# Token rows of the experts turned by DMA transposes, and weight tails copied by ScalarE

## The diff under test

The token rows of tiles 2 to 38 are turned by transposing DMA transfers from the SP queue, SBUF to SBUF, straight into `slot_t`; those of tiles 0 and 1 still go through TensorE and ScalarE, both ahead of the first product. ScalarE, in the place of the copy of the turned rows, copies the tail weights that VectorE copied. A transfer waits for the rows and for the products of the tile three before, which read the same buffer.

```diff
+        TURNED = 2
+        @block.sync
+        def _(sp):
+            for n in range(TURNED, N_T):
+                j = n % R
+                sp.wait_ge(rows_loaded[j], 16 * (n // R + 1))
+                if n >= S:
+                    sp.wait_ge(h_ready, 2 * (n - S + 1))
+                sp.dma_start_transpose(tt[:, n % S], parts_of(j)).then_inc(t_loaded[n % S], 16)
...
-            transposes(0, 0, 0, False)
+            for n in range(TURNED):
+                transposes(n)
             def step(s):
                 j = s.slot % S
                 pe.wait_ge(top_taken, s.n + 1)
                 pe.wait_ge(tail_taken, s.n + 1)
-                pe.wait_ge(t_copied, s.n + 1)
+                if s.known and s.n < TURNED:
+                    pe.wait_ge(t_copied, s.n + 1)
+                else:
+                    loads = (R // S) * s.group + s.slot // S + 1 - (j < TURNED)
+                    pe.wait_ge(t_loaded[j], 16 * loads)
...
                 hidden(j, 0)
-                if s.after(1):
-                    transposes(s.n + 1, s.group + (s.slot + 1) // R, (s.slot + 1) % R, True)
                 hidden(j, 1)
...
-            copy_t(0, 0, False)
+            def take_tail(n, j):
+                e = act.value_load(g.tile_expert[0:1, bass.ds(n, 1)], min_val=0, max_val=EXPERTS - 1)
+                nc.scalar.activation(w_tail[:, j:j + 1].rearrange("p s h f -> p s (h f)"), tails[:, bass.ds(e, 1), :], ACT.Copy).then_inc(tail_taken, 1)
+
+            for n in range(2):
+                take_tail(n, n)
+            for n in range(TURNED):
+                copy_t(n, n)
...
-                if s.after(1):
-                    copy_t(s.n + 1, (j + 1) % S, s.before(2))
+                if s.after(2):
+                    take_tail(s.n + 2, (s.slot + 2) % S)
...
             def take_hidden(e, j):
                 nc.vector.tensor_copy(w_top[:, j:j + 1].rearrange("p s h q f -> p s (h q f)"), tops[:, bass.ds(e, 1), :]).then_inc(top_taken, 1)
-                nc.vector.tensor_copy(w_tail[:, j:j + 1].rearrange("p s h f -> p s (h f)"), tails[:, bass.ds(e, 1), :]).then_inc(tail_taken, 1)
```

More of the change, by code:

```diff
@@ L1415, in experts @@
         rows_loaded = [sem(f"rows_loaded{j}") for j in range(R)]
-        t_ready, t_copied = sem("slot_t_ready"), sem("slot_t_copied")
+        t_ready, t_copied, t_loaded = sem("slot_t_ready"), sem("slot_t_copied"), [sem(f"slot_t_loaded{j}") for j in range(S)]
         h_ready, silu_done, hid_done = sem("h_ready"), sem("silu_done"), sem("hid_done")
@@ L1452, in _, with transposes @@
         def _(pe):
[L1453 to L1456, removed]
+            def transposes(j):
+                pe.wait_ge(rows_loaded[j], 16)
+                if j:
+                    pe.wait_ge(t_copied, j)
                 for c in range(4):
@@ L1507, in _, with copy_t @@
         def _(act):
-            def copy_t(n, j, reused):
+            def copy_t(n, j):
                 act.wait_ge(t_ready, n + 1)
-                if reused:
-                    act.wait_ge(h_ready, 2 * (n - S + 1))
                 nc.scalar.activation(tt[:, j].rearrange("p c t -> p (c t)"), t_ps[:, 0:4 * FT], ACT.Copy).then_inc(t_copied, 1)
-            copy_t(0, 0, False)
+            tails = g.w_tail.rearrange("p (e h) f -> p e (h f)", h=2)
+            def take_tail(n, j):
[5 more added lines that the diff above has]
+                copy_t(n, n)
             def step(s):
@@ L1543, in _ @@
             tops = g.w_top.rearrange("p (e h) q f -> p e (h q f)", h=2)
-            tails = g.w_tail.rearrange("p (e h) f -> p e (h f)", h=2)
             def take_hidden(e, j):
                 nc.vector.tensor_copy(w_top[:, j:j + 1].rearrange("p s h q f -> p s (h q f)"), tops[:, bass.ds(e, 1), :]).then_inc(top_taken, 1)
-                nc.vector.tensor_copy(w_tail[:, j:j + 1].rearrange("p s h f -> p s (h f)"), tails[:, bass.ds(e, 1), :]).then_inc(tail_taken, 1)
             def take_output(e, j):
```

## The program it belongs to

```python
gate = xf @ Wg.T + bg                                  # xf: 4096 tokens x 192, normalized
vals, idx = jax.lax.top_k(gate, 1)
probs = jax.nn.softmax(vals, axis=-1)
dispatch = jnp.sum(jax.nn.one_hot(idx, E) * probs[..., None], axis=1)
h = jax.nn.silu(jnp.einsum('td,efd->tef', xf, W1)) * jnp.einsum('td,efd->tef', xf, W2)   # 8 experts, f = 469
out = jnp.einsum('tef,edf,te->td', h, W3, dispatch)
```

## Where the time went without the edit

| | |
|---|---|
| median of 3 runs | 882.96 us (879.89 to 883.56) |
| the profiled execution's own time | 887.1 us |
| span of its profile | 884.8 us |
| busy over the span: TensorE, VectorE, ScalarE, GpSimd | 785.4, 724.5, 608.8, 284.8 us |
| gather of a tile's rows, issue to landing, 764 to 872 us | 3.3 us |
| scatter of a tile's output, the same stretch | 2.4 us |

### Profiler output for the unedited kernel

How to read it: one execution, slowest core, us unless ns; L and a number is a source line. 1 busy time by engine, 2 the same in 40 slices (tenths; PEclk the granted TensorE clock), 3 DMA queues, 4 the chain that set the end, 5 groups by cost and what they waited for, 6 DMA issues and landing times. The chain is left out here.

```text
span 884.8 us, 32156 instructions
## 1 busy us (share of the span) xinstructions
PE 785.4 (89%) x11946; PEld 487.2 (55%) x11946; DVE 724.5 (82%) x1022; ACT 608.8 (69%) x1139; POOL 284.8 (32%) x437
## 2 busy tenths in 40 slices
PE   3999938999999999999999999999988617999994
PEld 1768802444444444444444444444478617999994
DVE  6876767998999999999999999899347485888883
ACT  3675605888888888888888888888845603544442
POOL 5530000023343423303232233421015304666662
PEclk9999956999999999999999999999989657999998
DMA  6255973345555545444454545543044402222310
GB/s 175 72 144 176 365 225 101 101 126 135 137 145 139 134 128 135 125 120 129 135 137 132 140 135 145 150 125 84 4 179 133 166 0 75 81 82 83 97 57 8
DMA packets 69738, 109.71 MB, mean 124 GB/s; under 512 B 20139, under 2 KB 36681, under 8 KB 68146
## 3 DMA queue, kind: packets, MB, share of 16 engines
q1 hardware_dynamic: 59120, 75.49, 30.5%
q0 software_dynamic: 9248, 26.51, 10.6%
q10 hardware_dynamic: 1314, 6.95, 2.1%
HBM read 77.58 MB, written 33.19 MB: 125 GB/s over the span
## 5 line engine op out<-in xcount | busy, mean ns | idle before, releaser
L913 DVE TENSOR_REDUCE neg_max<-max_ps 128x1 f16<-128x1024 f32 x384 | 451.9, 1221 | 41.6 <-PE max_ps L762 33.9
L896 ACT ACTIVATE probs<-ring_ps 128x512 f32<-128x512 f32 x768 | 413.7, 596 | 68.7 <-PE ring_ps L796 60.0
L796 PE MATMUL ring_ps<-q_side,k_side 113*32 113x512 f16 x3072 | 241.1, 386 | 11.6 <-DMA q_side<-rel_split 8.3
L808 PE MATMUL out_ps<-probs,values 128*32 128x256 f32 x3072 | 200.4, 380 | 0.2 <-ACT probs L896 0.2
L762 PE MATMUL max_ps<-k_side,q_side 48*128 48x256 f16 x1536 | 137.5, 280 | 18.0 <-ACT ident L871 9.3
L808 PEld LDWEIGHTS out_ps<-probs,values 128*32 128x32 f32 x3072 | 92.7, 110 | 70.9 <-issue 1.0
L796 PEld LDWEIGHTS ring_ps<-q_side,k_side 113*32 113x32 f16 x3072 | 73.2, 94 | 96.8 <-ACT probs L896 38.7
L658 POOL COPY max_copies<-neg_max 128x32 f16<-128x32 f16 x48 | 10.1, 210 | 350.4 <-DVE neg_max L913 350.4
L762 PEld LDWEIGHTS max_ps<-k_side,q_side 48*128 48x128 f16 x1536 | 49.1, 95 | 121.9 <-issue 70.1
L1467 PE MATMUL hid_ps<-slot_t,w_top 128*118 128x128 f16 x312 | 69.0, 221 | 0.8 <-ACT slot_t L1513 0.8
L1468 PE MATMUL hid_ps<-slot_t,w_top 128*118 128x128 f16 x312 | 68.8, 221 | 0.0
(11 more groups left out here) (230 smaller groups left out, 1357.0 us busy)
## 6 DMA issues: line engine op xcount, KB each, us to landing
q_side<-rel_split SPq DMA_DIRECT2D x384, 64.0 KB, 2.3
q_side<-qk_split SPq DMA_DIRECT2D x192, 64.0 KB, 2.5
rel_split<-expert_weights ACTq DMA_DIRECT2D x6, 1024.0 KB, 4.9
rel_split<-expert_weights SPq DMA_DIRECT2D x6, 1024.0 KB, 6.1
q_side<-qk_split SPq DMA_DIRECT2D x48, 128.0 KB, 2.8
k_side<-qk_split SPq DMA_DIRECT2D x144, 32.0 KB, 1.8
token_rows<-tn_parts SPq DMA_DIRECT2D x8, 512.0 KB, 3.4
expert_weights<-in_w_t POOLq DMA_DIRECT2D x32, 117.2 KB, 3.0
```

The source lines that it names most:

```text
L796: last = nc.tensor.matmul(ring_ps[turn_of(k) % BANKS][at:at + COLS, :], k_side[slot(s)][:, tile * P + at:tile * P + at + COLS], queries, s ...
L808: last = nc.tensor.matmul(out_ps[quarter * 2 * HD:(quarter + 1) * 2 * HD, :], values[j][:, tile, :], probs[:, u % 2 * GROUP + 2 * i + quar ...
L896: nc.scalar.activation(probs[:, u % 2 * GROUP + i, :], ring_ps[turn_of(k) % BANKS][:], ACT.Exp).then_inc(exp_done, 1)
L913: nc.vector.tensor_reduce(neg_max[:, j % 2, t:t + 1], max_ps[t % 2][:], AX, ALU.max, negate=True).then_inc(tile_max, 1)
```

## Forecast, written ahead of the run

The prediction took TensorE, busy throughout the expert stage, to set the pace: 882.96 - 8.5 (transposes removed) + 0.5 (later start) gives about 875 us, with a range of 870 to 905.

## Timing with the edit

The kernel now needs 0.86% less time.

The kernel takes 873.62 us (median of 15 runs, 871.17 to 880.05), against 882.17 us for the kernel before in the same runs: a ratio of 0.9914, 95% interval 0.9895 to 0.9932. By that ratio it is 7.6 us less, between 6.0 and 9.3; the two medians lie 8.6 us apart.

A forecast was written before the change was run, and what follows sets the result against it.

The forecast's parts named there:

- the forecast's 8.5: Expert stage, TensorE: removing the four transposes' 0.23 us from 37 of the 39 tiles saves 8.5 us.
- the second tile's rows: Start of the expert stage: TensorE needs these rows too before its first product, put at 0.5 us more.
- The move of the tail copy: Expert stage: VectorE's 0.39 us copy goes to half-idle ScalarE, estimated there at 0.6 to 1.1 us, and should cost nothing.
- VectorE's relief: Expert stage: VectorE loses the 0.39 us tail copy, which was said to be not on the path.
- one must finish: SP queue, expert stage: one 128 KB transposing transfer has to finish every 3.2 us.
- The rival: Expert stage: transposing transfers take 4 us each, one after another; TensorE waits 30 us in all, 905 us; slower: 0.30.
- up to twice as slow stays hidden: SP queue: a transposing transfer up to twice a plain one's 2.8 us stays hidden in its 6.4 us.
- two steps, 6.4 us: Expert stage: time for a transfer to land after the products of the third tile before free its buffer.

## Looking back

### Why the prediction was right

**TensorE's time was the gain.** The forecast argued that the engine is busy for the whole stage, so that the 0.23 us which four transposes hold in each tile come off the end of the program, 8.5 us in 37 tiles. The main cause of the outcome is just that: a step went from 3.45 to 3.22 us, the stretch from the first product to the last from 137.67 to 129.84 us (7.83 us less), and the kernel from 882.17 to 873.62 us (ratio 0.9914, interval 0.9895 to 0.9932). When TensorE made the same transposes again, into a buffer that nobody reads and with everything else of the change in place, the kernel took 882.22 us beside 884.21 for the kernel before, a ratio of 0.9993 (0.9967 to 1.002). The 0.7 us between the forecast's 8.5 and the 7.83 are about what two late transfers cost in that profile: two steps of 3.50 and 3.72 us among steps of 3.22.

**The start cost what was put on it.** The forecast gave 0.5 us for the second tile's rows, which TensorE now needs before its first product. From the first gather to the first product it was 5.33 us and is 5.79: 0.46 us more. That is one pair of profiles. In the others the same stretch takes 5.67 us (DMA transposes alone) and 5.73 (the transposes made again as well), and 5.50 with the tail copy moved alone, so the cost is 0.2 to 0.5 us.

**The move of the tail copy was worth nothing, as forecast.** With the DMA transposes alone the kernel took 875.63 us (ratio 0.9913, 0.9882 to 0.9943), the same gain as with both; with the tail copy on ScalarE alone it took 882.36 us (0.9986, 0.9961 to 1.0012). The copy of 944 elements takes ScalarE 0.99 us, inside the 0.6 to 1.1 us estimated from the copy of 512 elements in 0.59; that is more than twice VectorE's 0.39 us, on an engine that had room, 27.16 of 40 us busy after the change. VectorE's relief, from 36.14 to 33.98 of 40 us between the kernel without the move and the one with it, let nothing start sooner that TensorE waited for.

**The transposing transfer kept up, but not as the forecast had it.** What the forecast left open was its time: no row showed one, and it took a plain 128 KB transfer of the same queue (2.8 us) as the measure. With its release put off until the tile just before was done, the transposing one landed in 2.8 us too (2.4 to 3.8), and the kernel took 974.52 us. The page "Advanced Engine Details and Errata" of the Trainium skill says, under "X-Bar Transpose (TRN2)", that transposing DMAs are as fast as regular ones; at this size these medians agree, 2.8 us beside 2.8. But that kernel's DMA engines were busy a share of 0.29. In the changed kernel, at 0.55 to 0.57, the semaphore updates in the trace (16 for each transfer) give 2.4 to 5.3 us from issue to the last of them, with a median of 3.6, for the 19 transfers between 764 and 862 us of which all are there. The plain ones ran in the attention stage, where the share was 0.49 (150 to 600 us); no run times a plain transfer beside the gathers and scatters of the experts, so whether one would do better there is open.

So a transfer mostly took longer than a step of 3.2 us, in which the forecast had said that one must finish. It kept up because transfers overlap. The SP queue (start, us, queue, line, operation) shows two that were issued 1.35 us apart:

```profile
773.76 1.19 SPq L1434 DMA_TRANSPOSE slot_t<-slot_rows  x1
...
775.11 1.20 SPq L1434 DMA_TRANSPOSE slot_t<-slot_rows  x1
```

By their last semaphore updates they landed at 777.05 and 778.56 us, 3.3 and 3.5 us after their issue and 1.5 us apart. The rival was a transfer that takes 4 us of the queue, one after another, with TensorE waiting 0.8 us in each tile, 905 us in all. Its time was not far off; what fell was the one after another. The forecast's "up to twice as slow stays hidden" holds only with that overlap, for which it gave no row: there it had luck.

**The lead was shorter than put.** The forecast gave the transfer two steps, 6.4 us, counted from the products that free its buffer. In the trace it is the gather of the rows that releases it more often, 24 times against 10. GpSimd gathers five tiles ahead of the tile that it scatters, but that is only some three steps ahead of TensorE's products. This is one gather in the timeline of the changed kernel and the transfer of the same rows; the product that reads them comes at 809.50 us:

```profile
800.47 1.06 POOL L1442 DMA_INDIRECT slot_rows<-token_rows,slot_token  x1 [0.31 <-issue]
...
803.90 1.19 SPq L1434 DMA_TRANSPOSE slot_t<-slot_rows  x1
```

The products that freed the transfer's buffer ended at 802.08, and it was issued 1.8 us later. It then had 5.6 us, and its last semaphore update comes 2.4 us after its issue. For most transfers that is margin enough, but not for all: two in the profile of the changed kernel took at least 5.1 and 5.3 us and held TensorE up by 0.3 and 0.5 us, and one in the kernel with the DMA transposes alone took 6.7 us and made its step 2.0 us longer.

### What to carry to other kernels

Where TensorE is busy for a whole stage, transposes on it are paid in full, however short: count what they hold in the weight-load stream (0.23 us a tile here), not the modelled length of a matmul. A transfer can take them over if its time from issue to landing fits between what releases it and the step that reads it, and that time is to be taken in the traffic of the changed kernel: here it was 3.6 us (up to 5.3) where the DMA engines were busy a share of 0.55, and 2.8 us at 0.29. With three buffers and steps of 3.2 us it fitted, with a few late ones; with one step's notice it cost 100 us (one run), in waits and in TensorE's clock. An engine's relief off the path, like VectorE's here, is worth nothing until something waits for it: look for such a wait before moving the work.

### What the runs showed that was not expected

In many steps GpSimd has no room left, though nothing of its program changed. These are its issues in the timeline of the kernel after, and below in the one with the whole change and TensorE's transposes made as well (start, us, operation, and in brackets the idle time before):

```profile
789.47 1.32 POOL L1457 DMA_INDIRECT out<-y,slot_token  x1 [0.30 <-issue]
791.10 1.30 POOL L1442 DMA_INDIRECT slot_rows<-token_rows,slot_token  x1 [0.30 <-issue]
792.70 1.31 POOL L1457 DMA_INDIRECT out<-y,slot_token  x1 [0.30 <-issue]
794.33 1.30 POOL L1442 DMA_INDIRECT slot_rows<-token_rows,slot_token  x1 [0.31 <-issue]
```

```profile
797.10 1.01 POOL L1457 DMA_INDIRECT out<-y,slot_token  x1 [1.04 <-issue]
798.42 1.08 POOL L1442 DMA_INDIRECT slot_rows<-token_rows,slot_token  x1 [0.31 <-issue]
800.55 1.01 POOL L1457 DMA_INDIRECT out<-y,slot_token  x1 [1.05 <-issue]
```

In the second of these, at steps of 3.45 us, an indirect transfer takes GpSimd 1.0 to 1.2 us, and a gap of about 1.0 us stands before each scatter. In the first, at 3.22 us, the same operations take 1.30 us in four steps of every six and follow each other after 0.30 us, so that the pair fills the step. The transposing transfers are in both kernels (DMA share 0.55 to 0.57), so it is not they alone that stretch them. Nor is it the shorter step alone. The kernel before has the long ones too, in about one step of four (a scatter of 1.30 us at 791.79, a gather of 1.39 us at 793.40), and with the DMA transposes alone nearly every step has them. With the tail copy moved alone there are none: scatters of 1.0 us, gathers of at most 1.18. So the long ones go both with the shorter step and with VectorE's tail copy. That they fall on other work of VectorE and are held up by it would fit, but no run tried it. Whether a further cut of TensorE's work in this stage would meet GpSimd first is likewise not shown; with the DMA transposes alone its pair fills nearly every step, and the step is still 3.23 us.
